# The V product of an attention unit in two parts of three key tiles

## The edit

`pv(u, part)` is called in the four steps of the next unit with part 0 to 3. Before, these parts hold key tiles 0 and 1, then 2, then 3 and 4, then 5. After, part 0 holds tiles 0, 1 and 2, part 2 holds tiles 3, 4 and 5, and parts 1 and 3 hold none; the increment of `pv_done` moves to part 2.

```diff
                 if part == 2:
                     pe.wait_ge(s["ev2"], QT * u + QT)
-                for k in ((0, 1), (2,), (3, 4), (5,))[part]:
+                for k in ((0, 1, 2), (), (3, 4, 5), ())[part]:
                     for h in range(2):
                         i = QT * h + k if k < QT else (2 * QT + h if k == QT else 2 * KT)
                         last = mm(ps[DH0 * h:DH0 * h + DH0, PVB, :], v0[:, u % 3, k, DH0 * h:DH0 * h + DH0],
                                   pT[:, u % 2, i, :], start=(k == 0), stop=(k == KT))
-                if part == 3:
+                if part == 2:
                     last.then_inc(s["pv_done"], 1)
```

## What the kernel has to compute

```python
x = x + _L0_xattn_ref(ctx_1024, _layernorm(x), ...)   # the change is here
x = x + _L0_ffn_ref(_layernorm(x), ...)
x = x + _L1_xattn_ref(_layernorm(x), ctx_1024, ctx_1024, mask, ...)
x = x + _L1_ffn_ref(_layernorm(x), ...)

def _L0_xattn_ref(x, latents, ...):
    xn, latn = _layernorm(x, ...), _layernorm(latents, ...)
    q = latn @ Wq
    k, v = jnp.split(jnp.concatenate([xn, latn], axis=1) @ Wkv, 2, axis=-1)
    # 16 heads of 64
    weight = jax.nn.softmax(jnp.einsum('bhld,bhnd->bhln', q * scale, k * scale), axis=-1)
    out = jnp.einsum('bhln,bhnd->bhld', weight, v)
    return out.reshape(b, l, INNER) @ Wo
```

## Where the time went without the edit

| what | value |
|---|---|
| time, median of 3 | 1191.65 us (1190.36 to 1191.79) |
| profiled execution: its own time / its span | 1187.11 us / 1185.2 us |
| granted TensorE clock, mean | 0.969 |
| TensorE busy | 1118.8 us (94%) |
| VectorE busy | 684.8 us (58%) |
| ScalarE busy | 590.8 us (50%) |
| V product (L480), 768 matmul records | 192.4 us busy, mean 609 ns, 64.9 to 708.6 us |

### Its profile

One profiled execution on the slowest core, in us unless ns is written; L12 is line 12 of the kernel. 1 busy time (PEld: TensorE's weight loads), 2 busy tenths in 40 slices (PEclk: granted clock), 3 DMA queues, 4 the chain that ended last, 5 costly groups with the idle time before them and its releaser, 6 DMA issues.

```text
span 1185.2 us, 19994 instructions
## 1 busy us (share of the span) xinstructions
PE 1118.8 (94%) x7312; PEld 773.8 (65%) x7312; DVE 684.8 (58%) x1467; ACT 590.8 (50%) x1200; POOL 180.8 (15%) x517
## 2 busy tenths in 40 slices
PE   1899999999999999999999998978999889999998
PEld 0666666776666776666766656644444468888887
DVE  6456556546665556556556647556777674444444
ACT  0466666656666556666566644144656432222222
POOL 2123221112111112111111110023222200000000
PEclk9999999999999999999999998588999879999999
DMA  6000000000000000000000002000000000000001
GB/s 149 1 2 1 1 1 1 2 1 1 1 1 1 1 1 1 1 1 2 1 1 1 1 1 84 0 1 1 1 0 0 1 1 19 19 18 18 18 19 36
DMA packets 18816, 12.22 MB, mean 10 GB/s; under 512 B 3649, under 2 KB 17841, under 8 KB 18737
## 3 DMA queue, kind: packets, MB, share of 16 engines
q1 hardware_dynamic: 15617, 9.58, 2.9%
q10 hardware_dynamic: 3120, 1.57, 0.5%
HBM read 10.10 MB, written 1.05 MB: 9 GB/s over the span
## 4 chain that ended last, share of the span: by engine, by line
PE 88%; DVE 7%; ACT 2%; issue 2%; DMA 1%; SPq 0%; POOL 0%; DVEq 0%; ACTq 0%
PE ps L480 15%; PE ps L441 12%; PE ps L454 11%; PE ps L749 7%; PE ps L462 4%; PE ps L741 4%; PE ps L743 4%; PE ps L742 4%; PE ps L375 3%; PE ps L376 3%; PE ps L374 3%; PE ps L418 2%; PE ps L630 2%; PE ps L612 2%; PE ps L651 1%
## 5 line engine op out<-in xcount | busy, mean ns | idle before, releaser
L1113 DVE TENSOR_REDUCE nmax<-ps 128x1 f32<-128x666 f32 x256 | 206.0, 846 | 119.0 <-PE ps L441 119.0
L810 ACT ACTIVATE prob<-ps,nmax 128x666 f32<-128x666 f32 x256 | 207.4, 820 | 3.5 <-DVE nmax L1113 3.5
L480 PE MATMUL ps<-pT,v 128*64 128x512 f32 x768 | 192.4, 609 | 0.6 <-DVE big L1133 0.6
L454 PEld LDWEIGHTS ps<-consts,prob 128*128 128x128 f32 x1024 | 109.6, 141 | 103.5 <-issue 52.9
L1126 DVE COPY pT<-ps 128x512 f32<-128x512 f32 x128 | 88.5, 692 | 149.2 <-PE ps L454 149.2
L441 PE MATMUL ps<-qk 64*128 64x334 f32 x1536 | 153.7, 331 | 0.8 <-ACT prob L810 0.8
L826 ACT COPY pT<-ps 128x512 f32<-128x512 f32 x128 | 75.0, 586 | 150.3 <-PE ps L464 150.3
L454 PE MATMUL ps<-consts,prob 128*128 128x128 f32 x1024 | 140.0, 280 | 1.9 <-ACT pT L826 1.8
L441 PEld LDWEIGHTS ps<-qk 64*128 64x128 f32 x1536 | 118.1, 187 | 27.9 <-issue 18.8
L1414 POOL COPY prob_tail<-prob 128x26 f32<-128x26 f32 x256 | 53.1, 207 | 427.9 <-ACT prob L810 427.9
L977 ACT ACTIVATE pT<-ps 128x512 f32<-128x512 f32 x64 | 38.3, 598 | 133.9 <-PE ps L743 127.5
(11 more groups left out here) (199 smaller groups left out, 1796.7 us busy)
## 6 DMA issues: line engine op xcount, KB each, us to landing
pT<-in_L_ffn_w_dram SPq DMA_DIRECT2D x8, 176.0 KB, 2.3
pT<-in_L_ffn_v_dram SPq DMA_DIRECT2D x8, 176.0 KB, 2.3
big<-in_L_xattn_Wkv_dram ACTq DMA_DIRECT2D x2, 512.0 KB, 9.8
pT<-in_L_ffn_w_dram SPq DMA_DIRECT2D x16, 64.0 KB, 2.2
out_dram<-big SPq DMA_DIRECT2D x4, 256.0 KB, 2.3
x<-in_x_dram SPq DMA_DIRECT2D x1, 768.0 KB, 10.5
big<-in_L_xattn_Wq_dram ACTq DMA_DIRECT2D x1, 512.0 KB, 5.6
wo<-in_L_xattn_Wo_dram SPq DMA_DIRECT2D x1, 512.0 KB
```

What stands on the lines that cost most here:

```text
L454: last = tr(ps[:, T0 + h, k * P:(k + 1) * P], prob[:, t % 3, h, k * P:(k + 1) * P], ident)
L480: last = mm(ps[DH0 * h:DH0 * h + DH0, PVB, :], v0[:, u % 3, k, DH0 * h:DH0 * h + DH0], pT[:, u % 2, i, :], start=(k == 0), stop=(k == KT))
L810: af(prob[:, t % 3, h, :].rearrange("p (c k) -> p c k", c=2), scores_view(h), ACT.Exp, bias=nmax[:, t % 3, h:h + 1], accum_out=den[:, t % ...
L1113: rd(nmax[:, t % 3, h:h + 1], scores_view(h), AX.XY, ALU.max, negate=True).then_inc(s["m_done"], 1)
```

## Timing with the edit

Slower: a run takes 2.7% more time than it did.

The changed kernel takes 1223.8 us (median; 1222.18 to 1224.81), the kernel before in the same comparison 1191.01 us (1190.25 to 1191.79): ratio 1.0274, 95% interval 1.0256 to 1.0292, 32.8 us slower. The profiled execution took 1224.51 us, its span is 1222.7 us. (The profiled execution of before, 1187.11 us, lies some 4 us under the median of its kernel, so the two spans differ by more than the medians do: 3.5 of the 37.5 us lie behind the first attention, where the same instructions took 121.0 us before and 124.5 after, at a mean granted clock of 0.79 and 0.75.)

The account below looks back on a forecast made before the run. TensorE's instruction stream, waits included, was taken to bound the first attention; +53 for longer V parts, less 4.5, 6 and 12.5 given back, net +30 us, gave 1222 us, between 1214 and 1230.

Parts of the forecast that it names:

- A key tile more: First and third steps of each unit, whose V parts grow to three key tiles: 0.85 us each, 62 x 0.85 = +53.
- The second step without a side job: 25 second steps with no other TensorE work to cover ScalarE's T0 copy: losing the V tile returns 0.18 us each, -4.5.
- The steps ahead of the first V part: Early steps of the first attention, run without V work: their waits were taken to recur unchanged in the steady steps.
- The six second steps with an output projection: Second steps whose output projection, about 2 us, covers the T0 copy: the whole 1.01 us comes back, -6 in all.
- The fourth step: Each unit's last step, with the V tail as side job: about 0.4 of 1.01 us comes back, -12.5 in all.
- The strongest way to the other side: T0 copy done early enough to leave no gap; only handovers count: 62 x 0.16 = 10 us less, 1182; faster 0.03.
- the 0.77 us for the copy: Step without V part or side job: of 1.04 us between transposes, 0.77 is TensorE's wait for ScalarE's copy of T0.

## Afterwards

### Why the prediction was right

The measured outcome is +32.8 us, from 1191.0 to 1223.8 us (ratio 1.0274, 1.0256 to 1.0292). Its main cause: two of the four steps of each unit get only 0.21 and 0.35 us shorter when their V part of one key tile (1.01 us of TensorE) is taken out, because waits for ScalarE and VectorE take its place, while the same tile costs 0.86 and 0.91 us in the steps that receive it. TensorE's idle time ahead of the four-block transposes rose from 1.9 to 34.0 us. 1222 us were predicted, with 1214 to 1230 as the range.

- A key tile more costs 0.85 us in a step that has V work already, said the prediction: measured 0.86 in the first step, and 0.91 in the third (the scores ahead of it stretch by 0.05 us, as ScalarE's exponentials of the second step end only at their start). 31 x (0.86 + 0.91) = +55, where +53 was forecast.
- The second step without a side job was to give back only 0.18 us of 1.01, because TensorE then waits 0.77 us for ScalarE's copy of bank T0, which two groups of transposes share. The trace of the changed kernel has this wait in these 25 steps to the hundredth, and the step shrinks from 4.20 to 3.99 us. The steps ahead of the first V part, which the kernel before already ran without V work, were a true sample of them.
- The six second steps with an output projection were to give the whole 1.0 us back: they do, and they don't wait. With only the first two steps of a unit changed the kernel took 1207.7 us, +17.2, and had exactly 25 more waits for the copy.
- The fourth step was to give back 0.4 us: 0.35 measured. Its eight transposes, stretched from 1.09 to 1.38 us, were taken as they stood and not explained. They hold a second wait, for VectorE's output of the V tail, which follows the two maxima of the scores. With the maxima taken over half of the columns the stretch was gone (1.07 us) and the changed kernel took 1213.1 us. With only the last two steps of a unit changed the kernel took 1207.8 us, +17.3.
- The strongest way to the other side, no gap and two handovers of 0.16 us less for each unit, 1182 us, did not come: the handovers did fall away (three tiles in one go take 2.73 us, the two old parts 1.86 and 1.01), but the gaps are larger.

One reading was incomplete, without harm to the sum. The prediction named the 0.77 us for the copy as what keeps the second step long. With the copy and its transposes left out in 24 of these steps the changed kernel took 1221.6 us, 2.2 us less, where 0.77 us and 0.49 us of work for each would have been 30. TensorE then waited 1.08 us at the next projection, for VectorE, which takes the previous projection's low part out of the same bank only behind both maxima. Either limit alone holds the step at almost the same length, 3.99 us with the copy and 3.95 without. With the copy left out and the maxima shortened the step fell to 3.27 us and the kernel to 1199.5. Shortening the maxima alone left the second steps at 3.99 us, with their wait of 0.77 us.

Here luck had a part. The prediction took its 0.18 us between the last transpose ahead of the V part and the first behind it, a stretch that ends before the projection where VectorE's queue can be waited for. It came close to the 0.21 us of the whole step because that queue ends 0.04 us too early to show behind the copy; had it ended later, the step would have given back less than was read.

The wait for the copy fits what the Trainium skill says in "Perfetto Trace Analysis", under "Matmuls": independent groups of matmuls should rotate through PSUM banks so that the copy out of one overlaps the next group. Here two groups of transposes share a bank, and the rows show 0.77 us for it where nothing else stands between them. That rotating this bank alone would have helped is not what the runs show.

What stays open: whether another order on VectorE, with the low part ahead of the maxima, would lower the floor in a kernel that leaves nothing out. It wasn't tried.

### What to carry to other kernels

Work that stands between a write to a bank and its reuse is cheap as long as it is no longer than the copy and the queues behind it: here 1.01 us of it cost 0.21 or 0.35 us, and 0.86 or more where it was moved to. Before moving such work out of a step, find a step of the same trace that runs without it, and subtract whole steps; a wait that a row names may hide another right behind it. If one removed wait brings nothing, look for the next idle time in the same step before giving the cause up.

### What the runs showed of the hardware

A V part, that is a run of 128x64 matmuls in two column halves between full-width transposes, costs about 0.15 us on top of its tiles: 1.01, 1.86 and 2.73 us for one, two and three key tiles at the full granted clock, 0.85 to 0.87 for each further tile. The Trainium skill, "TensorEngine Tiling (Array Packing)", states in its list of key properties that a change of the tiling mode drains TensorE. The trace agrees in that a V part costs more than its tiles; it does not show that this is the reason, as no run here has the same matmuls without the change of width.

The granted clock of TensorE was 1.00 (the 2.4 GHz level) in the stretch from the first V part to the last, before and after. TensorE was idle for 33 us of it in the changed kernel and for 1 us before, with no wait over 0.8 us, and the clock was not lowered there.
